# Values' products of a head at the end of a head's work instead of behind the next head's opening scores

## The edit

The call of `values` for a head moves from behind the next head's first two score pieces to the end of the part in which the head's probabilities are halved, ahead of those score pieces. Its arguments change so that the same head is meant.

```diff
                     score_piece(h, j, 1 - par, 0)
                     score_piece(h, j, 1 - par, 1)
-                if has(s, -2 if j else -3):
-                    values((s - 2) * HG + j - 1, (j - 1) % HG, par if j else 1 - par, s)
                 if isinstance(s, int) and s == UNITS + 2 and j == 0:
                     project(UNITS + 1, 1, 0, range(2 * 3 * C, 2 * 3 * C + 12))
...
                 if turned:
                     turned_piece(t, (j - 3) % HG, unit_par, 2)
                 project_next(d)
+                if has(s, -2):
+                    values((s - 2) * HG + j, j, par, s)
                 if isinstance(s, int) and s == UNITS + 2 and j == 1:
                     project(UNITS + 1, 1, 0, range(2 * 3 * C + 12, 3 * 3 * C))
```

## What the kernel has to compute

```python
q, k, v = jnp.split(jnp.einsum('bsd,od->bso', x, w_qkv) + b_qkv, 3, axis=-1)
scores = jnp.einsum('bqhd,bkhd->bhqk', q, k) * scale + alibi[None, :, None, :]
scores = jnp.where(causal[None, None, :, :], scores, jnp.float32(-1000000000.0))
attn = jax.nn.softmax(scores, axis=-1)
out = jnp.einsum('bhqk,bkhd->bqhd', attn, v).reshape(B, S, D)
return jnp.einsum('bsd,od->bso', out, w_out) + b_out
```

## Baseline

| | before |
|---|---|
| time, median of 3 (lowest, highest) | 1505.54 us (1505.31, 1507.99) |
| profiled execution: time, span | 1505.56 us, 1503.8 us |
| TensorE matmul busy | 1483.3 us, 99% |
| VectorE busy | 659.8 us, 44% |
| ScalarE busy | 624.2 us, 42% |
| GpSimd busy | 318.1 us, 21% |
| granted TensorE clock, mean | 0.997 |

### Profiler output for the unedited kernel

One profiled execution on the slowest core, in us unless ns is written; L12 is line 12 of the kernel. 1 busy time (PEld: TensorE's weight loads), 2 busy tenths in 40 slices (PEclk: granted clock), 3 DMA queues, 4 the chain that ended last, 5 costly groups with the idle time before them and its releaser, 6 DMA issues.

```text
span 1503.8 us, 23197 instructions
## 1 busy us (share of the span) xinstructions
PE 1483.3 (99%) x7991; PEld 1090.0 (72%) x7991; DVE 659.8 (44%) x1281; ACT 624.2 (42%) x957; POOL 318.1 (21%) x266
## 2 busy tenths in 40 slices
PE   8899999999989999999999999999999999999998
PEld 6788888888877888888888884444478844444786
DVE  5577777777866477612234554321200041212012
ACT  4576767677765333332244332311133222111332
POOL 6343444444652343444000000000000000000000
PEclk9999999999999999999999999999999999999999
DMA  8554545546536222332233221222212223222122
GB/s 251 163 150 115 148 128 128 148 117 160 161 87 242 95 84 84 98 126 98 71 98 90 85 78 57 84 84 70 84 56 75 79 70 140 81 73 84 56 71 98
DMA packets 67038, 160.37 MB, mean 107 GB/s; under 512 B 9668, under 2 KB 10948, under 8 KB 66940
## 3 DMA queue, kind: packets, MB, share of 16 engines
q1 hardware_dynamic: 66394, 158.41, 35.2%
q10 hardware_dynamic: 576, 1.05, 0.2%
HBM read 124.44 MB, written 8.52 MB: 88 GB/s over the span
## 4 chain that ended last, share of the span: by engine, by line
PE 94%; issue 1%; DVE 0%; ACT 0%; POOL 0%; POOLq 0%; DVEq 0%; ACTq 0%
PE bank L1880 26%; PE bank L764 18%; PE bank L1291 14%; PE bank L1924 13%; PE bank L1591 12%; PE bank L812 3%; PE bank L786 2%; PE bank L775 2%; PE bank L1936 1%; PE bank L1609 0%; PE bank L885 0%; PE bank L877 0%; PE bank L1313 0%; PE bank L1305 0%; PE bank L1618 0%
## 5 line engine op out<-in xcount | busy, mean ns | idle before, releaser
L1880 PE MATMUL bank<-x2t_hi,gu 128*128 128x512 f16 x896 | 339.6, 379 | 0.0
L1880 PE MATMUL bank<-x2t_lo,gu 128*128 128x512 f16 x896 | 339.6, 379 | 0.0
L764 PE MATMUL bank<-t_hi,w_hi 128*128 128x512 f32 x408 | 170.8, 419 | 3.4 <-POOL t_lo L428 3.4
L625 DVE CUSTOM_DVE_ANT_0 biased_scores<-bank,diagonal 128x512 f32<-128x512 f32 (+3 forms) x256 | 120.2, 488 | 102.7 <-PE bank L775 89.4
L1880 PEld LDWEIGHTS bank<-x2t_hi,gu 128*128 128x128 f16 x896 | 87.7, 98 | 105.5 <-issue 0.5
L1880 PEld LDWEIGHTS bank<-x2t_lo,gu 128*128 128x128 f16 x896 | 87.7, 98 | 105.1
L1924 PE MATMUL bank<-wd,h_hi 128*128 128x512 f32 x416 | 162.2, 390 | 0.0
L1924 PE MATMUL bank<-wd,h_lo 128*128 128x512 f32 x416 | 161.9, 389 | 0.0
L764 PE MATMUL bank<-t_lo,w_hi 128*128 128x512 f32 x408 | 161.5, 396 | 0.0
L764 PE MATMUL bank<-t_hi,w_lo 128*128 128x512 f32 x408 | 160.8, 394 | 0.0
L1790 DVE SCALAR_TENSOR_TENSOR gated<-bank,gated 128x512 f32<-128x512 f32 x56 | 38.7, 692 | 245.3 <-PE bank L1880 245.3
(11 more groups left out here) (176 smaller groups left out, 2432.4 us busy)
## 6 DMA issues: line engine op xcount, KB each, us to landing
gu<-in_gate_up SPq DMA_DIRECT2D x56, 512.0 KB, 3.5
stack<-qk SPq DMA_DIRECT2D x192, 128.0 KB, 2.4
w_raw<-in_wqkv SPq DMA_DIRECT2D x46, 512.0 KB, 4.0
dw_raw<-in_dense SPq DMA_DIRECT2D x42, 512.0 KB, 3.5
ctx_raw<-in_ctx SPq DMA_DIRECT2D x64, 256.0 KB, 2.6
wd_raw<-in_down SPq DMA_DIRECT2D x56, 256.0 KB, 2.6
att_t_scratch<-att_t SPq DMA_DIRECT2D x16, 256.0 KB, 4.2
resid<-in_x SPq DMA_DIRECT2D x2, 2048.0 KB, 9.7
```

Of the source, the lines that this page charges most:

```text
L625: last = nc.vector.tensor_tensor_reduce(out=biased_scores[:, lo:lo + width], in0=score[k][:, lo:lo + width], in1=diagonal[:, T - width:T], ...
L764: last = nc.tensor.matmul(proj[(par + kind) % 2][:, :], w_half[a][:, kind, c, :], x_half[b][:, batch, c, :], start=(n % (3 * C) == 0), sto ...
L1880: last = nc.tensor.matmul(bank[:, :], gu[:, p, g, c, :], x2t_half[half][:, b, c, :], start=(c == 0 and half == HI), stop=(c == C - 1 and h ...
```

## A guess before measuring

The prediction took TensorE, busy for 99% of the span, as the bound. It added 16 us of waits for m_lo and 2 us of seams to 1505.5 us, giving 1523.5 us; predicted 1523 us, range 1512 to 1530.

## On the chip

The edit cost 1.6% of the run time.

| | before | after |
|---|---|---|
| time, median (lowest, highest) | 1506.44 us (1505.31, 1507.99) | 1529.07 us (1528.28, 1529.92) |
| ratio, 95% interval | | 1.0158 [1.0145, 1.0172] |
| profiled execution: time, span | 1505.56 us, 1503.8 us | 1529.92 us, 1528.2 us |
| TensorE matmul busy | 1483.3 us | 1493.7 us |
| granted TensorE clock, mean | 0.997 | 0.997 |

What follows compares the result with a forecast made beforehand.

Steps and rivals of the forecast that it cites:

- What bounds the stretch: Attention stretch: TensorE is the bound, busy for 99% of the span, with no slack to win lost time back.
- The opening scores come 0.77 us later, and VectorE's chain with them: Next head's opening scores: they and VectorE's pass over them start 0.77 us later, moving the chain through m_lo by 0.77 us.
- The slack of 0.30 us between m_lo's end and the turned piece: First and third heads: m_lo ended 0.30 us before the turned piece, so TensorE would stand for 0.77 - 0.30 = 0.47 us.
- 0.1 us for the signal and the weight load: At each turned piece waiting for m_lo: an estimated 0.1 us more for the signal and the no longer hidden weight load.
- 0.55 predicted: TensorE's wait before the turned piece: 0.47 us of standing plus an estimated 0.1, about 0.55 us, twice a unit.
- the predicted 29 heads: First and third heads of each unit: the wait for m_lo occurs in some 29 heads, 16 us altogether.
- 0.03 us a head for the seams: Where the values' short products meet other work: 0.03 us allowed for each of 60 heads, 2 us.
- The products' own input is no worry: Values' products at their new place: VectorE ends the probabilities' lower half at 317.24, before the products start at 318.90.
- The strongest way to the other side: Turned scores don't feel m_lo; values hide better behind a projection, saving 0.05 us a head: 1502.5 us; faster by over 0.2%: 0.04.
- The predicted 18 us: Whole kernel: the loss from 16 us of waits for m_lo and 2 us of seams, added to 1505.5 us.

## Afterwards

### Why the prediction was right about the cause and short on two of its terms

The kernel became 1.58% slower, 1529.07 us against 1506.44. The main cause is that TensorE stands in two of every four heads, waiting for m_lo, a result of VectorE that is read out of the bank which the next turned scores overwrite: the values' products, now ahead of the opening scores, make VectorE's whole chain up to m_lo 0.77 us later, and the trace has 29 such waits of about 0.7 us each. With m_lo made ahead of the maxima of the second score piece in the changed kernel, 0.95 us earlier in VectorE's work, and nothing else undone, the time was 1509.16 us (1.0026 [1.0013, 1.0039] of the kernel before). The same earlier m_lo in the kernel before left it at 1506.65 us. With only the values of heads 0 and 2 moved, behind which no m_lo is made, the kernel took 1508.01 us; with only those of heads 1 and 3 moved, 1530.25 us.

**What bounds the stretch.** The prediction took TensorE as the bound, with no slack to win time back. That held: the four parts of a unit became 1.66 us longer together, and over 14 units that is the measured loss.

**The opening scores come 0.77 us later, and VectorE's chain with them.** This held. m_lo ended 1.21 us behind TensorE's flip of the maxima before (313.43 to 314.64) and 1.98 us behind it after (301.98 to 303.96): 0.77 us more. VectorE's passes up to m_lo kept their times, and no work was added.

**The slack of 0.30 us between m_lo's end and the turned piece.** That 0.77 - 0.30 = 0.47 us of lateness remain held too: m_lo was ready 0.48 us behind the time when the turned piece was due (303.96 against 303.48), and 0.49 us behind it in the mean of all 29 waits, worked out from the timelines.

**0.1 us for the signal and the weight load.** This is the step that failed: the prediction added an estimated 0.1 us to each wait, and this term was mis-sized. From m_lo's end to the start of the turned piece it took 0.14 us, and its three products then took 0.57 us up to the next projection product (304.10 to 304.67) where they had taken 0.47 (314.94 to 315.41): 0.24 us in all. In the mean of the 29 waits it is 0.09 + 0.10 = 0.19 us. Before, both lay hidden in the slack: the weight load of the turned piece started 0.13 us behind m_lo's end and 0.17 us ahead of its product (314.77 against 314.94); after, load and product started together (304.09 and 304.10). The Trainium skill, Perfetto Trace Analysis, section Per-engine timelines, says that a VectorE instruction's recorded end does not include the spreading of its semaphore update; the 0.14 us between the two records agree with that, without showing what they consist of. The wait thus costs 0.48 + 0.24 = 0.72 us in this part and 0.49 + 0.19 = 0.68 us in the mean. From the parts' lengths it is about 0.7 (0.78 less 0.06, and 0.74 less 0.04, the seams measured with the early m_lo), against the 0.55 predicted. The trace has the predicted 29 heads, and over them that is 20 us instead of 16.

**0.03 us a head for the seams.** A seam is the place where the values' short products meet other work. This term was half of what it should have been. The expensive first product behind the values did move, from the projection to the scores: the score pieces now take 0.55 us (301.43 to 301.98) where they took 0.47 (312.19 to 312.66). The product that used to stand behind the values gained little, as it now stands behind the scores' short last one: 0.28 us to the next where no flip lies between, and 0.31 where one does. A part without the wait is 0.06 to 0.08 us longer, near 4 us over 60 heads instead of 2. With only the values of heads 0 and 2 moved, where nothing waits, the kernel took 1508.01 us, 1.0013 [1.0000, 1.0025] of before.

**The products' own input is no worry.** This held in all but one head. There VectorE's lower half of the probabilities took 3.68 us instead of 1.49 and TensorE waited 1.09 us for it. That is 1 of the 24 us. In one more head it took 3.66 us, and TensorE did not wait.

**The strongest way to the other side.** It supposed that the turned scores do not feel m_lo, as its recorded end would lie behind the real one, and that the values hide better behind a projection product. Neither is so: in all 29 waits the turned piece started behind m_lo's recorded end, by 0.05 us or more, and the seams cost time.

With both terms as measured, 20 and 4 us, and the one head's 1 us, the sum is 25 us: more than the 22.6 us between the medians, and within what the ratio's interval allows (21.8 to 25.9 us). The predicted 18 us gave 1523 us; the measured 1529.07 lies near the upper end of the range of 1512 to 1530.

What stays open: why the turned piece started 0.13 or 0.14 us behind m_lo's end in ten of the 29 waits, all in first parts, and only 0.05 or 0.06 in the other 19, as in the third part of this unit (m_lo ended at 317.92 + 0.27 = 318.19 there, and the turned piece began at 318.24). No run took this apart.

### What to carry to other kernels

Before a block of work is moved in the queue of the bounding engine, list what now starts later, follow each such start through the other engines to the next thing that the bounding engine waits for, and compare the block's length with the slack there. Here 0.77 us met 0.30 us of slack, in every second head. What the slack hid, the signal and the weight load, is then paid too: 0.19 us a wait here. The cure here lay on the other engine's side and gave back 20 us: a short operation that frees a bank went ahead of the passes that happened to stand before it in its engine's queue.

An idle time in a bracket is too short by as much as the pipelined records overlap; compare starts with the usual distance of starts instead.

### What the runs showed of the hardware

In these kernels VectorE's halving of the probabilities is stretched when it starts while GpSimd (POOL in the rows) subtracts, and a slack that held in 63 heads failed in one. In the changed kernel VectorE's lower half of the probabilities took 3.68 us in one head, at the end of which TensorE stood. The timeline of all engines there, VectorE, GpSimd and TensorE:

```profile
415.52 2.60 POOL L365 TENSOR_TENSOR w_lo<-w_raw,w_hi 128x1024 fp32r<-128x1024 f32 x1
...
415.78 3.68 DVE L633 TENSOR_TENSOR pt_lo<-prob_t,pt_hi 128x1280 f16<-128x1280 f32 x1
...
418.06 1.77 POOL L373 TENSOR_SCALAR_AFFINE_SELECT prob_t<-prob_t 128x384 f32<-128x384 f32 x1
...
419.52 0.22 PE L812 MATMUL bank<-v,pt_hi 128*128 128x102 bf16 x1 [1.09 <-DVE pt_lo L633]
```

GpSimd's subtraction runs until 418.12 and VectorE's, which has two inputs in the same memory, ends 1.34 us later; GpSimd's masking, 0.51 to 0.84 us in the other heads, is recorded with 1.77 us and ends at 419.83, behind VectorE. The kernel before has such heads too, as this one:

```profile
306.84 2.40 POOL L365 TENSOR_TENSOR w_lo<-w_raw,w_hi 128x1024 fp32r<-128x1024 f32 x1
308.65 1.95 DVE L633 TENSOR_TENSOR pt_lo<-prob_t,pt_hi 128x1280 f16<-128x1280 f32 x1
```

There 20 of the 64 took 1.73 to 2.58 us, without a wait of TensorE; in the changed kernel it is 6 of 64, and two of them are the longest (3.68 and 3.66 us). All 26 began while a GpSimd subtraction ran and ended 1.34 to 1.36 us behind its end; the other 102 met no GpSimd work and took 1.48 or 1.49 us. The Trainium skill, SBUF — State Buffer, section SBUF: two separate sides, describes the pair of ports that the two engines share as an exclusive lock held for a whole instruction by the one that starts first, which a VectorE operation with two SBUF inputs needs against a GpSimd operation that reads SBUF. The 26 heads agree with that. No run here took GpSimd's work away, so the cause is a reading and not shown.

The weight load in front of a product of 32-bit operands is recorded with 0.19 us, one of 16-bit operands with 0.10 us; the first stands behind the values' short products at every seam, and may be the reason for the 0.08 us that the score pieces grew by. This was not tested by itself.
